# Attention over 6,404 keys: the value products spread over all five score chunks, and a wider third score matmul

**Profiler page.** One profiled execution on the slowest core, in us unless ns is written; L12 is line 12 of the kernel. 1 busy time (PEld: TensorE's weight loads), 2 busy tenths in 40 slices (PEclk: granted clock), 3 DMA queues, 4 the chain that ended last, 5 costly groups with the idle time before them and its releaser, 6 DMA issues. The chain is left out here.

```text
span 2674.4 us, 53048 instructions
## 1 busy us (share of the span) xinstructions
PE 2214.1 (83%) x20036; PEld 1184.3 (44%) x20036; DVE 2475.5 (93%) x3614; ACT 2010.5 (75%) x1862; POOL 1427.8 (53%) x1863
## 2 busy tenths in 40 slices
PE   8899999788887887778887788877877888878886
PEld 4454455334444444444444444444444444444443
DVE  6998757699999999999999999999999999958997
ACT  4455444378888888888888888888888888865654
POOL 2432223145667676676766667676676766540001
PEclk9999999967778888887878877788778777779999
DMA  7566554599999999999999999999999999990000
GB/s 229 144 158 139 109 119 106 131 193 178 198 184 200 208 175 208 198 191 190 204 203 176 207 202 188 190 198 202 182 202 196 187 201 174 188 216 30 16 21 24
DMA packets 1406581, 445.80 MB, mean 167 GB/s; under 512 B 1337444, under 2 KB 1377892, under 8 KB 1405224
## 3 DMA queue, kind: packets, MB, share of 16 engines
q1 hardware_dynamic: 1391288, 402.62, 80.6%
q10 hardware_dynamic: 15120, 41.05, 5.7%
HBM read 80.70 MB, written 44.12 MB: 47 GB/s over the span
## 5 line engine op out<-in xcount | busy, mean ns | idle before, releaser
L914 DVE TENSOR_SCALAR_CACHE_REDUCE arena<-a_ps_s 128x1281 f32<-128x1281 f32 (+1 forms) x1280 | 1823.7, 1487 | 14.3 <-PE a_ps_s L854 7.7
L961 ACT ACTIVATE arena<-arena,a_bias,a_row_scale 128x3328 uint8<-128x3328 f32 (+1 forms) x512 | 1560.5, 3049 | 231.3 <-POOL a_bias L1026 231.1
L854 PE MATMUL a_ps_s<-arena,q_rep 96*128 96x512 bf16 (+2 forms) x3840 | 1201.8, 434 | 346.2 <-DVE arena L914 317.0
L854 PEld LDWEIGHTS a_ps_s<-arena,q_rep 96*128 (+1 forms) x3840 | 310.3, 108 | 780.1 <-DVE arena L914 451.4
L867 PEld LDWEIGHTS a_ps_o<-v_head,a_nT 128*128 128x128 f16 x13056 | 525.9, 102 | 255.1 <-issue 140.8
L867 PE MATMUL a_ps_o<-v_head,a_nT 128*128 128x32 f16 x13056 | 514.6, 182 | 19.5 <-POOL a_nT L1034 18.2
L1033 POOL CAST a_nT<-arena 128x1664 int16<-128x1664 uint8 x256 | 402.2, 1571 | 201.9 <-DMA arena<-arena 200.3
L1034 POOL CAST a_nT<-arena 128x1664 int16<-128x1664 uint8 x256 | 403.6, 1577 | 0.0
L1022 POOL TENSOR_SCALAR a_row_max<-a_row_max,a_part_max 128x1 f32<-128x1 f32 x256 | 92.5, 361 | 347.3 <-DVE arena L914 340.6
L376 POOL TENSOR_TENSOR p_rest<-p_kq,p_parts 128x512 f32<-128x512 f32 (+1 forms) x51 | 75.2, 1475 | 287.7 <-ACT p_parts L486 287.7
L406 PE MATMUL p_ps_k<-p_wkv,p_ctxT 128*128 128x512 f32 (+1 forms) x408 | 186.1, 599 | 0.0
(11 more groups left out here) (151 smaller groups left out, 1923.0 us busy)
## 6 DMA issues: line engine op xcount, KB each, us to landing
k_parts_transposed<-arena SPq DMA_DIRECT2D x25, 768.0 KB, 6.6
values<-arena SPq DMA_DIRECT2D x51, 256.0 KB, 6.6
p_ctx<-in_ctx_dram SPq DMA_DIRECT2D x25, 512.0 KB, 5.0
arena<-k_parts_transposed ACTq DMA_DIRECT2D x42, 240.1 KB, 4.3
arena<-in_L_ffn_W_dram SPq DMA_DIRECT2D x8, 1024.0 KB, 8.0
arena<-k_parts_transposed ACTq DMA_DIRECT2D x42, 160.1 KB, 3.6
a_late_v<-values ACTq DMA_DIRECT2D x21, 288.0 KB, 4.3
a_late_v<-values ACTq DMA_DIRECT2D x21, 256.0 KB, 4.3
```

Source lines behind the costliest of these rows:

```text
L854: last = nc.tensor.matmul(ps_s[:, b, n0:n0 + w], q, k_parts[0:3 * HD, slot, start[c] + n0:start[c] + n0 + w], start=True, stop=True)
L914: nc.vector.tensor_scalar(s_row[:, u, start[c]:start[c] + size[c]], ps_s[:, (u + c) % 2, 0:size[c]], 1.0, None, ALU.mult, ALU.max, accum_o ...
L961: nc.scalar.activation(out, s_row[:, u, keys_of_half[half]], ACT.Exp, scale=row_scale[:, u, 0:1], bias=bias[:, u:u + 1], accum_out=zsum[:, ...
```

**Timings so far.**

| | before |
|---|---|
| time, median of 3 runs | 2672.44 us (2672.35 to 2679.45) |
| span of the profiled execution | 2674.4 us |
| VectorE busy | 2475.5 us (93%) |
| TensorE matmul busy | 2214.1 us (83%) |
| ScalarE busy | 2010.5 us (75%) |
| GpSimd busy | 1427.8 us (53%) |
| VectorE copies of scores (L914) | 1823.7 us, 1,280 of 1487 ns |
| score matmuls (L854) | 1201.8 us, 3,840 of 434 ns |
| value products (L867) | 514.6 us, 13,056 of 182 ns |

**Task.**

```python
q = _fq_sym(q, axis=-1)
k = _fq_sym(k, axis=-1)
v = _fq_sym(v, axis=2)
attn = jnp.einsum('bhqd,bhkd->bhqk', q, k)
attn = jax.nn.softmax(attn.astype(jnp.float32), axis=-1)
attn = _fq_unsigned(attn, axis=-1)
out = jnp.einsum('bhqk,bhkd->bhqd', attn, v)
```

**Change tried.** The 51 tiles of the value products of a row are dealt to five places instead of four: 11, 10, 10 and 10 behind chunks 1 to 4, and the last 10 behind chunk 0 of the row after. That last part takes its lag of four rows and, at a change of heads, its own slot of the values. The third score matmul of chunks 0 to 3 takes 512 columns instead of 256 or 257; the columns behind the chunk are keys of the next chunk, land in PSUM and are not read. ScalarE's copy of an output moves from behind both exponentials, two rows late, to between the two, three rows late.

```diff
-    TAKE_LAG = 2
...
-    V_PARTS = {1: (0, 13), 2: (13, 26), 3: (26, 39), 4: (39, KT)}
+    V_PARTS = {1: (0, 11), 2: (11, 21), 3: (21, 31), 4: (31, 41), 0: (41, KT)}
...
-                    w = min(BANK, size[c] - n0)
+                    w = BANK if c < NCH - 1 else min(BANK, size[c] - n0)
...
-                if lo == HALF_TILES:
+                if lo < HALF_TILES <= hi:
                     pe.wait_ge(turned[u][1], (row - u) * 8 + 16)
...
-            def row_of_scores(row, token, u, slot, v_slot):
+            def row_of_scores(row, token, u, slot, v_slot, tail_slot):
+
                 q = q_rep[0:3 * HD, slot, ds(token * P, P)]
                 for c in range(NCH):
                     scores(row, c, (u + c) % 2, slot, q)
-                    if c in V_PARTS and not (isinstance(row, int) and row < LAG):
-                        values(row - LAG, (u - LAG) % 2, v_slot, c)
+                    lag = LAG + (c == 0)
+                    if not (isinstance(row, int) and row < lag):
+                        values(row - lag, (u - lag) % 2, tail_slot if c == 0 else v_slot, c)
...
             for h in range(H):
                 rows_of_head(h, h % 2, h // 2 + 1)
+            values(ROWS - LAG - 1, (LAG + 1) % 2, 1, 0)
             for row in range(ROWS - LAG, ROWS):
                 for part in V_PARTS:
                     values(row, row % 2, 1, part)
...
+                    if half == 0 and row >= LAG:
+                        take_output(row - LAG, (u - LAG) % 2)
...
                     exponent(row, t % 2)
-                    if not (isinstance(row, int) and row < TAKE_LAG):
-                        take_output(row - TAKE_LAG, t % 2)
```

More of the change, by code:

```diff
@@ L882, in rows_of_head @@
                 pe.wait_ge(head_loaded[slot], FIRST_LOADS if h < 2 else FIRST_LOADS + (loaded - 1) * 144)
[L883 to L889, removed]
+                for t in range(LAG + 1):
+                    if t == LAG:
+                        if h >= EARLY_HEADS:
+                            pe.wait_ge(v_rounded, (h - EARLY_HEADS + 1) * ROUND_PARTS)
+                    row_of_scores(h * QT + t, t, t % 2, slot, 1 - slot if t < LAG else slot, 1 - slot)
                 if h < 2:
-                    for t in range(4, QT):
+                    for t in range(LAG + 1, QT):
                         if t == QT // 2:
                             pe.wait_ge(late_q_loaded[h], 48)
-                        row_of_scores(h * QT + t, t, t % 2, slot, slot)
+                        row_of_scores(h * QT + t, t, t % 2, slot, slot, slot)
                     return
@@ L898, in rows_of_head @@
                     for u in range(2):
-                        row_of_scores(h * QT + (2 * i + u), 2 * i + u, u, slot, slot)
+                        row_of_scores(h * QT + (2 * i + u), 2 * i + u, u, slot, slot, slot)
             for h in range(H):
                 rows_of_head(h, h % 2, h // 2 + 1)
+            values(ROWS - LAG - 1, (LAG + 1) % 2, 1, 0)
             for row in range(ROWS - LAG, ROWS):
@@ L1003, in _ @@
                 rows_of_head(h, h % 2, last=(h == H - 1))
-            for row in range(ROWS - TAKE_LAG, ROWS):
+            for row in range(ROWS - LAG, ROWS):
                 take_output(row, row % 2)
```

**Effect.** Run time went up by 0.96%.

The change made the kernel slower: 2702.98 us (2702.11 to 2703.54) against 2672.51 us (2672.35 to 2679.45) beside it, medians of four executions each, a ratio of 1.0096 with a 95% interval of 1.0078 to 1.0115. The prediction was 2655 us, between 2640 and 2690. The ratios in this document are not quotients of the medians shown; here that quotient would be 1.0114, inside the interval. One of the ten executions of a later kernel (the loads held by the value products) took 2869.61 us at a granted clock of 0.73, against 0.93 in the others, and its ratio leaves that one out.

What follows compares the result with a forecast made beforehand. VectorE was taken to pace the attention stage (busy 1801 of 1842 us). Of 37 us above full-clock rows, 4 (reciprocals) and about 10 (waits) stay; some 23 go, less 5: 18 us off, 2655 us, between 2640 and 2690.

Steps and rivals of the forecast that it cites:

- the engines other than TensorE get the same work: Attention stage: other engines' work unchanged; the output copy moves between the two exponentials, its values long done; no cost counted.
- about 10 us of waits at head boundaries: Attention stage, head boundaries: about 10 of the 37 us above full-clock rows are waits that stay.
- this hole: TensorE behind chunk 0: 0.60 us idle, often followed by clock falls; ten products fill it, clock expected near full.
- the 23 us on offer: Attention stage: some 23 of 37 us above full-clock rows go; less 5 us, 18 us off.
- the 5 us for the falls that remain: Attention stage: 5 us taken off the gain for remaining clock falls, which now cost more.
- its strongest rival: Score matmuls: clock falls as often, 256 more columns a chunk add 91 us, about 2763 us; slower by over 0.3%: 0.17.
- the draw: Attention stage: with a third of the clock falls left, the change already neither gains nor loses.

**Why the prediction was wrong.**

Three things must be kept apart.

**The main cause: loads that started 4.4 us earlier in the row.** The prediction said that the engines other than TensorE get the same work, and that ScalarE's copy of the output merely moves to a place where its values are long done. This step failed. The work was the same; the wait that went with the copy was not. It had stood ahead of ScalarE's loads of keys, queries and values for the next head, and held them until 4.71 us after the start of the row's first exponential. With the change they started 0.35 us after it, and DMA transposes took up to 13.4 us from issue to landing, against 10.1 us at most before. TensorE waited for them, and VectorE for TensorE: gaps of over 0.5 us grew from 6.6 to 28.4 us, 22 of the 29 us that the stage lost. The runs show it in both directions. Issuing the same loads ahead of the copy in the kernel before, and nothing else, gave 1.0121 of the time before. Moving the copy alone gave 1.0080. Holding the loads in the changed kernel until 4.82 us brought it from 1.0096 to 1.0022 and the long gaps to 7.2 us. The second transposes of rows 0, 2 and 4 of a head, in flight when the larger loads start early, follow: 6.7 us on average from issue to landing before, 9.6 us with the change, 6.6 us with the loads held until 4.82 us. The place matters on both sides: held until 6.05 us, the kernel took 1.0047, with 22.6 us of long gaps. The prediction also counted about 10 us of waits at head boundaries as staying. The long gaps before were 6.6 us in three places, all in row 8 of a head, and they are the term that grew.

The DMA share of the stage was 1.06 in the profile before, and the whole program moved 445.80 MB in 1.4 million packets, 95% of them under 512 B. That share should have raised the question of what starts when. The Trainium skill, page "DMA: Bandwidth & Descriptors", section "Queues, rings and completion order", says that each DMA engine goes round-robin between the queue rows it has work for, a packet at a time. The traces agree in so far as the transposes of rows 0, 2 and 4 slow down when the loads start early (9.6 us against 6.7) and those of rows 6 to 15, which have only few loads beside them, hardly do (6.3 against 6.0); none of them shows the order inside an engine.

**The clock rose, and the gain was given back.** The prediction said that the clock often falls behind the 0.60 us of idle time that TensorE has behind chunk 0, where no value products stood, that filling this hole keeps the clock up, and that 18 of the 23 us on offer would come back. The direction was right: the granted clock of the stage went from 0.79 to 0.92. The size was not. The 23 us on offer were sized well: the short gaps of VectorE (0.03 to 0.5 us above the 1.412 us of a copy, reciprocals left out) were 21.6 us before. The term that was mis-sized is the 5 us for the falls that remain: the short gaps were 30.3 us in the changed kernel, and 24.3 us with the loads held. By the granted clock, about 16% of the stage still ran at 1.2 GHz (0.92), against 42% before (0.79). The three score matmuls of a chunk last longer at 1.2 GHz by the extra columns, 1.46 against 1.25 us, and from one copy to the next it is 1.70 instead of 1.52 us. The kernel before with the wide matmul alone shows most plainly how the two cancel: 104 short gaps of 0.24 us each instead of 172 of 0.13 us, clock 0.93, ratio 1.0002. In the changed kernel there are 162 of 0.19 us. The prediction had this price in its strongest rival, 91 us if all falls stay, and put only 5 us of it into its own sum. With 91 us lost if all stay and 23 us gained if all go, 5 us allow for about 4% of the falls, and the draw is at a fifth of them left, not at the third that it named.

**The hole was not the cause of the falls, or not the only one.** Spreading the products without the extra columns filled the hole, and the clock sank to 0.59 with the time at 1.0171; the early loads were in this kernel too, and moving the copy alone, which brings them, gave 0.76 and 1.0080. The extra columns without the spreading left the hole, and the clock rose to 0.93. It was the columns that lifted the clock. The Trainium skill, page "TensorE: Matmul & The Clock Gate", section "A second HAM failure mode: psum-queue depth-cycling", tells of a kernel whose small idle times between groups of matmuls let the clock swing between its two levels. The trace before agrees, with 0.79 and an idle time of 0.60 us ahead of chunk 1's scores, but with this one idle time closed and no extra columns the clock was lower, 0.59.

The rival that the prediction named, the clock falling as often as before with 256 more columns in each chunk, did not happen and was not the reason for the main loss. That the second transpose waits for the late value products was a theory of mine too, and does not hold. Two kernels in which it does not wait for them took no less time: 2711.0 us with 28.3 us of long gaps against 2702.98 us with 28.4, and, with the loads held, 2685.42 us against 2680.75 us. Nor was it that the copy between the exponentials delays the second one: with the copy there and the loads held the ratio was 1.0022, and with the copy left behind both exponentials and the loads early it was 1.0121.

What stays open: the last 0.22% (about 6 us) is not split. The short gaps of 26.4 us with the loads held against 23.5 us before can be a part of it, but they come from one execution each, and the stage of those two differs by only 1.8 us. Of the three starts that were tried, 0.35, 4.8 and 6.05 us after the exponential, the one near that of before cost least; why was not traced inside the DMA engines.

**What to carry to other kernels.**

A wait in an engine's program orders everything behind it, also the DMA issues that have nothing to do with it: before moving an instruction with its wait, list what stood behind it and ask when that will now start. Where the DMA engines are near full, the time at which a load starts is part of the design, and is better held by a wait of its own than by accident. Work that is added to lift TensorE's clock is paid at the low clock too: count the slow chunks that remain at their new price.

**What the runs showed of the hardware.**

- The granted clock answers to columns that compute nothing of use: with spread products it was 0.59 without and 0.92 with 1,020 discarded columns a row, in the same stage at nearly the same pace of VectorE.
- ScalarE issues DMAs while an activation ahead of them in its program is still running: in the changed kernel a load was issued at 1511.55 us, 0.02 us behind the start of a 3.16 us exponential. In the kernel before, where the copy's wait stood ahead of it, a load of the same kind was issued 4.61 us behind the start of its row's exponential.
- The same loads cost 1.2% of the kernel (1.0121, interval 1.0068 to 1.0174) by their place alone, and the longest second transpose grew from 10.1 to 14.3 us. These are the lines of SyncE's second transposes, the kernel before first, then the kernel before with the loads early:

```profile
DMA to landing us min/median/max: 5.6/6.1/10.1
```

```profile
DMA to landing us min/median/max: 5.6/6.5/14.3
```
